# Spreading the rows of u on the chip instead of through HBM, in a two-layer graph attention kernel

### Which function is being tuned?

```python
def _L0_gnn_ref(h, adj, a):                  # h = x: 8192 x 64, adj: 8192 x 8192 of 0 and 1
    e = h @ a[:D, :] + (h @ a[D:, :]).T      # u of the row's node + v of the column's node
    e = jnp.where(e > 0, e, 0.2 * e)
    attention = softmax(jnp.where(adj > 0, e, MASK_VAL), axis=1)
    return relu(attention @ h)

def _L1_gnn_ref(x, adj_matrix, W, a):
    h = x @ W
    e = leaky_relu((h @ a1)[:, None] + (h @ a2)[None, :], 0.01)
    e = jnp.where(adj_matrix > 0, e, MASK_FILL)
    return elu(softmax(e, axis=1) @ h)

x = _layernorm(x + _L0_gnn_ref(x, adj, L0_gnn_a))
x = _layernorm(x + _L1_gnn_ref(x, adj, L1_gnn_W, L1_gnn_a))
```

### Which lines change?

The rows of u of groups 1 to 7 and of layer 1 no longer go through HBM. GpSimd multiplies the identity by u (128 x 1024, fp32) between its loads; TensorE multiplies ones with that diagonal in two halves, in one PSUM bank; ScalarE copies each half back over the diagonal. The transpose of u, its store, layer 1's store and the eight reads go away.

```diff
+ROWS_MADE = (1, 2, 3, 0, 4, 5, 6, 7)
+SPREAD = {(0, 17): (1, 0), (0, 20): (1, 1), (2, 23): (0, 0), (2, 26): (0, 1)}
+COPY_ROW = {(0, 22): (1, 0), (0, 25): (1, 1), (2, 28): (0, 0), (2, 31): (0, 1)}
+for _g in range(1, GROUPS - 1):
+    SPREAD |= {(_g, 8): (_g + 1, 0), (_g, 11): (_g + 1, 1)}
+    COPY_ROW |= {(_g, 13): (_g + 1, 0), (_g, 16): (_g + 1, 1)}
...
+            def diagonal(g):
+                u = own_uv[:, :, 0] if g == 0 else uv[:, of_group(g), 0]
+                pool.tensor_tensor(row_of(g).rearrange("p (b n) -> p b n", b=GB),
+                                   ident[:, :].unsqueeze(1).to_broadcast([P, GB, P]),
+                                   u.unsqueeze(2).to_broadcast([P, GB, P]), ALU.mult).then_inc(diagonal_made, 1)
...
+                if c == 5:
+                    pool.wait_ge(u_by_node, 1)
+                    diagonal(1)
                 for n in loads_after.get(c, ()):
+                    pass_of, place = divmod(n - ADJ_SLOTS, BATCHES)
+                    if 1 <= pass_of < GROUPS - 1 and place == 2:
+                        pool.wait_ge(u_by_node, 2)
+                        pool.wait_ge(sign_ready, LAST[PASS_OF["rows", pass_of - 1]] + 1)
+                        diagonal(pass_of + 1)
+                    if pass_of == 2 and place == 8:
+                        pool.wait_ge(h_copied, 2)
+                        diagonal(0)
                     load(n)
...
-            sp.wait_ge(u_ready, 1)
-            sp.dma_start(u_dram[GN:N].rearrange("(b p) -> b p", p=P), u_by_block[GB:BLOCKS, :]).then_inc(u_stored, 16)
-            sp.wait_ge(u_stored, 16)
-            load_row(1, 1, u_loaded[1])
             for g in range(GROUPS):
-                if 1 <= g < GROUPS - 1:
-                    sp.wait_ge(sign_ready, LAST[PASS_OF["rows", g - 1]] + 1)
-                    load_row((g + 1) % U_SLOTS, g + 1, u_loaded[(g + 1) % U_SLOTS])
                 if g >= 1:
                     sp.wait_ge(rows_ready, g)
                 sp.dma_start(x_res[:, :, :], x_rows[:, of_group(g), :]).then_inc(res_loaded, 16)
-                if g == 1:
-                    sp.wait_ge(h_copied, 2)
-                    store_by_node(own_uv[:, :, 0], u1_stored)
-                    sp.wait_ge(u1_stored, 16)
-                    load_row(U_SLOTS, 0, u1_loaded)
...
+            def spread(g, half):
+                pe.wait_ge(diagonal_made, ROWS_MADE.index(g) + 1)
+                if half == 1:
+                    pe.wait_ge(row_made, 2 * ROWS_MADE.index(g) + 1)
...
+                nc.tensor.matmul(acc[:, OTHER, :], ones[:, :], row_of(g)[:, half * BANK:(half + 1) * BANK],
+                                 start=True, stop=True).then_inc(row_spread, 1)
...
+                if kind == "rows" and (g, s) in COPY_ROW:
+                    row, half = COPY_ROW[g, s]
+                    act.wait_ge(row_spread, 2 * ROWS_MADE.index(row) + half + 1)
+                    nc.scalar.copy(row_of(row)[:, half * BANK:(half + 1) * BANK], acc[:, OTHER, :]).then_inc(row_made, 1)
```

More of the change, by code:

```diff
@@ L93 @@
 WEIGHTS, NORM, KEEP_NORM, BOUND = 1, 4, 8, 15
-NODE_U, TRANSPOSE_U, KEEP_U, NODE_SUM, SUM_NODES = (9, 12), 15, 17, (5, 16), 22
+NODE_U, NODE_SUM, SUM_NODES = (9, 12), (5, 16), 27
+ROWS_MADE = (1, 2, 3, 0, 4, 5, 6, 7)
[4 more added lines that the diff above has]
+    COPY_ROW |= {(_g, 13): (_g + 1, 0), (_g, 16): (_g + 1, 1)}
 ROW_EXPONENTS, ROW_EXPS = 24, 31
@@ L97, with build @@
 OWN_SCALE = (15, 16)
-def build(nc, x_rows, adj_t, a0_row, a1, w, w_t, u_dram, out):
+def build(nc, x_rows, adj_t, a0_row, a1, w, w_t, out):
     ctx = ExitStack()
@@ L122, in build @@
         u_rows = sb("u_rows", [P, U_SLOTS + 1, GN])
-        u_by_block = sb("u_by_block", [BLOCKS, P])
         u1_row = u_rows[:, U_SLOTS, :]
@@ L180, in build @@
         v_products = sem("v_products")
-        u_stored, u1_stored, u1_loaded = sem("u_stored"), sem("u1_stored"), sem("u1_loaded")
-        u_loaded = [sem(f"u_loaded{i}") for i in range(U_SLOTS)]
+        diagonal_made, row_spread, row_made = sem("diagonal_made"), sem("row_spread"), sem("row_made")
         ident_made, ones_made = sem("ident_made"), sem("ones_made")
@@ L185, in build @@
         bound_in, product_made, u_by_node = sem("bound_in"), sem("product_made"), sem("u_by_node")
-        own_u_ready, u_transposed, u_ready = sem("own_u_ready"), sem("u_transposed"), sem("u_ready")
+        own_u_ready, sum_kept = sem("own_u_ready"), sem("sum_kept")
         v_ready, stat_in, stat_out = sem("v_ready"), sem("stat_in"), sem("stat_out")
@@ L258, in uv_of, with row_of @@
             return own_uv[:, :, :] if k == 0 else other_uv[:, k % OWN_GROUPS, :, :]
+        def row_of(g):
+            return u1_row if g == 0 else u_rows[:, g % U_SLOTS, :]
         def in_final(t):
@@ L485, in project @@
                 ins.then_inc(h_made, 1)
+            def spread(g, half):
+                pe.wait_ge(diagonal_made, ROWS_MADE.index(g) + 1)
+                if half == 1:
+                    pe.wait_ge(row_made, 2 * ROWS_MADE.index(g) + 1)
+                elif g == 1:
+                    pe.wait_ge(bound_in, 1)
+                elif g == 2:
+                    pe.wait_ge(sum_kept, 1)
+                nc.tensor.matmul(acc[:, OTHER, :], ones[:, :], row_of(g)[:, half * BANK:(half + 1) * BANK],
+                                 start=True, stop=True).then_inc(row_spread, 1)
             def sum_nodes(layer):
@@ L503, in _ @@
                     if s == TRANSPOSE:
+                        pe.wait_ge(row_made, 2 * (ROWS_MADE.index(min(g + 1, GROUPS - 1)) + 1))
+                        if g >= 2:
+                            pe.wait_ge(h_copied, 2 * (g - 1))
                         transpose(g - 1)
@@ L523, in _ @@
                         .then_inc(norm_made, 1)
[L524 to L528, removed]
                 if t in JOINED:
@@ L532, in _ @@
                     step(t)
+                if kind == "rows" and (g, s) in SPREAD:
+                    row, half = SPREAD[g, s]
+                    if half == 0 and g >= 1:
+                        pe.wait_ge(h_copied, 2 * (g - 1 + (row == 0)))
+                    spread(row, half)
                 if n == 0 and s == SUM_NODES:
-                    pe.wait_ge(u_ready, 1)
+                    pe.wait_ge(row_made, 2)
                     sum_nodes(0)
@@ L557, in sign @@
                         else:
-                            act.wait_ge(u_loaded[g % U_SLOTS], 16 * ((g + 1) // U_SLOTS))
+                            act.wait_ge(row_made, 2 * (ROWS_MADE.index(g) + 1))
                         act.wait_ge(v_ready, len(X_PARTS))
                     else:
-                        act.wait_ge(u1_loaded, 16)
+                        act.wait_ge(row_made, 2 * (ROWS_MADE.index(0) + 1))
                 if kind == "own" and s % GROUP_STEPS == 0:
@@ L657, in _ @@
             y, o = num[:, :, 0:F], tmp[:, :, 0:F]
-            def keep_u():
-                dve.wait_ge(u_transposed, 1)
-                nc.vector.tensor_copy(u_by_block[:, :], acc[0:BLOCKS, OTHER, 0:P]).then_inc(u_ready, 1)
             def make_minus(t):
@@ L880, in keep_sum @@
                 dve.wait_ge(sum_made, layer + 1)
-                link(nc.vector.tensor_copy(sums[layer][:, :], acc[:, OTHER, 0:FE]))
+                nc.vector.tensor_copy(sums[layer][:, :], acc[:, OTHER, 0:FE]).then_inc(sum_kept, 1)
+                dve.wait_ge(sum_kept, layer + 1)
             nc.vector.memset(ones[:, :], 1.0)
@@ L967, in _ @@
                         nc.vector.reduce_sum(uv[:, blocks, 0], product_u[:, blocks, :], AX.X).then_inc(u_by_node, 1)
-                    if s == KEEP_U:
-                        keep_u()
                     if s in NODE_SUM:
@@ L1125 @@
     by_name = dict(zip(in_maps[0], args))
-    u_dram = nc.dram_tensor("u_dram", (N,), FP32, kind="Internal").ap()
     out = nc.dram_tensor("out", (P, GB, F), FP32, kind="ExternalOutput").ap()
-    build(nc, *(by_name[name] for name in ("x_rows", "adj_t", "a0_row", "a1", "w", "w_t")), u_dram, out)
+    build(nc, *(by_name[name] for name in ("x_rows", "adj_t", "a0_row", "a1", "w", "w_t")), out)
     results = run_bass_kernel_spmd(nc, in_maps, core_ids=list(range(CORES))).results
```

### What did one profiled run look like?

How to read it: one execution, slowest core, us unless ns; L and a number is a source line. 1 busy time by engine, 2 the same in 40 slices (tenths; PEclk the granted TensorE clock), 3 DMA queues, 4 the chain that set the end, 5 groups by cost and what they waited for, 6 DMA issues and landing times.

```text
span 918.5 us, 21673 instructions; the slowest of 8 cores (908.6 to 918.5 us)
## 1 busy us (share of the span) xinstructions
PE 729.3 (79%) x9388; PEld 702.0 (76%) x9388; DVE 607.0 (66%) x1101; ACT 643.7 (70%) x637; POOL 115.7 (13%) x179
## 2 busy tenths in 40 slices
PE   1598678876576887998777888998777888998983
PEld 0498668776566777998777878998777788998973
DVE  4999546555445457794656457785656467885897
ACT  2777647765365676998767677997766777997740
POOL 3864300000000000010000000010000000010010
PEclk9799989999888999999999999999999999999997
DMA  7999999999999999999999999999999999999400
GB/s 120 76 85 86 102 104 81 97 83 58 61 67 115 94 86 97 87 93 88 91 94 92 89 87 101 88 93 88 98 87 94 87 87 87 88 92 87 44 1 12
DMA packets 23956, 77.31 MB, mean 84 GB/s; under 512 B 4862, under 2 KB 5046, under 8 KB 23734
## 3 DMA queue, kind: packets, MB, share of 16 engines
q0 software_dynamic: 18432, 67.12, 89.6%
q1 hardware_dynamic: 5206, 8.75, 4.1%
q10 hardware_dynamic: 224, 0.07, 0.1%
HBM read 276.96 MB, written 0.29 MB: 302 GB/s over the span
## 4 chain that ended last, share of the span: by engine, by line
DMA 59%; DVE 13%; PE 8%; ACT 7%; another core or an unknown queue 5%; issue 5%; POOL 1%; SPq 0%; DVEq 0%; POOLq 0%
DMA adj_sb<-adj_t 55%; PE acc L455 8%; ACT minus_sb L570 7%; DVE plus_sb L679 4%; DMA own_adj<-adj_t 3%; DVE minus_sb L672 2%; DMA adj_sb<-x_rows 2%; POOL stage L249 0%; DVE w_pair L957 0%; DVE plus L858 0%; DVE sum_part L973 0%; POOL plus L335 0%; DVE plus L701 0%; DVE stage L694 0%
## 5 line engine op out<-in xcount | busy, mean ns | idle before, releaser
L570 ACT ACTIVATE minus_sb<-u_rows,uv 128x1024 int8<-128x1024 f32 x512 | 555.4, 1140 | 180.4 <-PE acc L455 167.3
L455 PE MATMUL acc<-plus,plus_sb 128*128 128x195 bf16 x4480 | 442.3, 252 | 148.7 <-DVE plus_sb L679 146.3
L455 PEld LDWEIGHTS acc<-plus,plus_sb 128*128 128x128 fp8e4 x4480 | 386.2, 99 | 169.5 <-issue 163.2
L672 DVE TENSOR_TENSOR minus_sb<-minus_sb,adj_sb 128x1024 int16<-128x1024 int16 x224 | 153.9, 689 | 245.7 <-DMA adj_sb<-adj_t 236.6
L455 PE MATMUL acc<-minus,minus_sb 128*128 128x130 f16 x4544 | 315.6, 222 | 0.0
L455 PEld LDWEIGHTS acc<-minus,minus_sb 128*128 128x128 fp8e4 x4544 | 289.3, 99 | 0.6
L679 DVE TENSOR_TENSOR plus_sb<-adj_sb,minus_sb 128x1024 int16<-128x1024 int16 x224 | 153.0, 685 | 5.6 <-PE acc L455 5.6
L305 POOL DMA_DIRECT2D adj_sb<-adj_t x112 | 59.1, 529 | 669.0 <-DVE plus_sb L679 635.5
L672 DVE TENSOR_TENSOR minus_sb<-minus_sb,own_adj 128x1024 int16<-128x1024 int16 x60 | 43.7, 734 | 21.7 <-DMA own_adj<-adj_t 15.8
L570 ACT ACTIVATE minus_sb<-u_rows,other_uv 128x1024 int8<-128x1024 f32 x48 | 51.3, 1141 | 7.2 <-PE acc L455 7.0
L679 DVE TENSOR_TENSOR plus_sb<-own_adj,minus_sb 128x1024 int16<-128x1024 int16 x56 | 39.2, 700 | 3.9 <-PE acc L455 3.9
(11 more groups left out here) (168 smaller groups left out, 340.9 us busy)
## 6 DMA issues: line engine op xcount, KB each, us to landing
adj_sb<-adj_t POOLq DMA_DIRECT2D x112, 512.0 KB, 43.0
own_adj<-adj_t POOLq DMA_DIRECT2D x16, 512.0 KB, 28.7
u_rows<-u_dram SPq DMA_DIRECT2D x8, 512.0 KB, 14.0
x_res<-x_rows SPq DMA_DIRECT2D x8, 256.0 KB, 13.6
adj_sb<-x_rows SPq DMA_DIRECT2D x1, 1024.0 KB, 17.1
adj_sb<-x_rows SPq DMA_DIRECT2D x1, 768.0 KB, 11.0
adj_sb<-x_rows SPq DMA_DIRECT2D x1, 256.0 KB, 8.1
out<-stage SPq DMA_DIRECT2D x1, 256.0 KB, 3.0
```

What stands on the lines that cost most here:

```text
L455: ins = nc.tensor.matmul(acc[:, bank + b // per_bank, place:place + cols], masks[:, j, (block + b) * P:(block + b + 1) * P], parts[:, firs ...
L570: ins = nc.scalar.activation(minus_slot(t)[:, j, :], row, ACT.Sign, bias=v)
L672: tt(signs, signs, adjacency(t), ALU.bitwise_and).then_inc(minus_made, 1)
```

### What were the times without the change?

| | before |
|---|---|
| time, median of 3 | 917.98 us (917.07 to 921.82) |
| profiled execution | 920.35 us, span 918.5 us on its slowest core (core 6) |
| busy share of the span | PE 79%, PEld 76%, DVE 66%, ACT 70%, POOL 13% |
| chain that ended last | DMA 59%, DVE 13%, PE 8%, ACT 7% |
| 150 to 250 us | PE 69.88 us busy of 100, DMA share 1.02, 76 GB/s |
| 450 to 550 us | PE 79.00 us busy of 100, DMA share 1.02, 91 GB/s |
| 750 to 840 us | PE 85.13 us busy of 90, DMA share 1.02, 88 GB/s |
| 840 to 890 us | PE 43.16 us busy of 50, DMA share 0.39, 37 GB/s |
| reads of u rows issued by SP at | 95.6, 120.2, 275.4 (two), 347.4, 451.7, 554.1, 656.6 us |
| layer 1's u stored by SP, issued at | 205.84 us |

### Faster or slower?

The edit saved 4.3% of the run time.

The kernel after takes 880.88 us (median of 4, 877.38 to 882.25), against 918.38 us of the kernel before on the same chip (917.07 to 921.82). The ratio is 0.9574, with a 95% interval of 0.9552 to 0.9595: about 39 us faster.

The account below looks back on a forecast made before the run. The adjacency stream through full DMA engines was taken to bound the kernel. Store (about 20 us) and reads (20 to 25) give back 40 to 45 us, less 2 to 5 of added work; forecast 876 us, range 862 to 896.

Parts of the forecast that it names:

- that term: Layer 1's store of u, 4 KB, slows the adjacency stream in three slices; removing it gives back about 20 us.
- the pace: From about 90 to 840 us the kernel runs at the adjacency stream's rate, some 88 GB/s with nothing else queued.
- The prediction's way to be slower: Adjacency rate set by HBM, nothing comes back; each diagonal holds the next load 2.6 us: 939 us; chance of slower 0.04.
- the term of the reads: Eight reads of rows, 512 KB each, go away: 2.5 to 3.2 us a row, 20 to 25 us in all.
- The added work: GpSimd's diagonals, TensorE's products and ScalarE's copies: 2 to 5 us reach the end, as pass 0's feature products are delayed.

### Why was the prediction right, and where it was not?

**The main cause.** The larger part of the gain is a store that is no longer made: u of layer 1, 4 KB, written to HBM as 1024 pieces of 4 bytes beside a full adjacency stream. With that store alone put back into the changed kernel, and nobody waiting for it before the end, the kernel took 901.3 us; with 4 KB stored in eight pieces of 512 bytes at the same point and to the same place it took 881.99 us. So the store in small pieces cost 19.3 us of the 39. The prediction had put the store at about 20 us, from the three slices before in which the rate fell to 58 to 67 GB/s, and that term held. The Trainium skill, DMA: Bandwidth & Descriptors, Specifications, wants transfers of at least 512 bytes for line rate and says that smaller ones are done as a read, a change and a write. The two stores agree, 901.3 us with 4 bytes and 881.99 us with 512; how the engines do it inside isn't seen in these runs.

**What bounds the kernel.** The prediction took the adjacency stream for the pace, with every other engine waiting for it. This held before and after: the DMA share is 1.02 in each of nine stretches from 90 to 810 us of the changed kernel, and VectorE still waits for the loads:

```profile
DVE minus_sb L696 <- DMA adj_sb<-adj_t: 186.1, 70, 6.3
```

(the waits of the changed kernel: us in total, times, longest). Near the stream's end TensorE is nearly full as well, 58.88 us busy of the 60 from 750 to 810 us; before, it was 40.25 of the 40.5 us from 784 to 824.5. The prediction's way to be slower, a stream that runs at the same rate whatever else is queued, so that nothing comes back, fell with the 39 us that came back.

**The step that failed: the size of the term of the reads.** The prediction gave the eight reads 2.5 to 3.2 us each, 20 to 25 us in all. It read this off bytes that land and off a queue's busy time: while a row landed, the rate rose from 88 to about 121 GB/s, so the row counted as paid for in part only, and its queue took 3.2% of 100 us. Of the 0.67 MB that this queue moved there the row is 0.52, which makes 2.5 us of the 3.2, so the upper end was too high already by the prediction's own line. With eight such reads alone added, to a kernel in which no row is made, the time went from 881.29 to 896.58 us: 15.3 us, or 1.9 us a row. The page shows what was overlooked: the core reads 272.76 MB of HBM and lands 73.10 MB, since each adjacency entry shrinks from four bytes to one on its way. By bytes of HBM a row is a quarter of a load, not as large as one, and 0.52 MB at the 335 GB/s that the adjacency reads is an estimated 1.6 us, 12.5 us for eight. This is nearer to the 15.3 us than the prediction was. The rate read over the whole span fits as well: 310 GB/s with the eight reads and 310 GB/s in the changed kernel, though the one read 4.20 MB more. That bytes read are what limits the stream is argued from these figures; whether HBM or the DMA engines' reading of it sets the limit, no run here shows.

**The added work.** The prediction let 2 to 5 us of it reach the end. With diagonals, spreads and copies left out the kernel took 881.29 us, against 880.88 us with them, so none of it was seen; the spread of the runs is some 3 to 5 us, so 2 us cannot be ruled out. The first diagonal, which the prediction expected to delay pass 0, does hold up GpSimd: it issued load 12 of the adjacency (counted from 0) 22.1 us after load 8, and 19.7 us after it without the diagonal. At load 127, the last, nothing of that was left (786.3 and 786.1 us). The sizes were right or too high: GpSimd's diagonal was put at 2.6 us and took 2.05, and the spreads were put at 3.4 us a row and took 2.2. There is room for them: TensorE still waits 100.3 us for masks, and ScalarE 122.2 us for TensorE. The other half of the prediction's way to be slower, each diagonal holding back the next load by 2.6 us, did not come about either: of the eight buffers for loads the others go on filling while GpSimd makes a diagonal, and the DMA share stays at 1.02 in those stretches.

**The sum.** 19.3 us of store and 15.3 us of reads are 34.6 us of the measured 39 (0.0426 of 918 us). The other 4 to 5 us are not assigned. They do not show at the first store, 28 KB of u by block at 87 us: the kernel with the eight reads has no such store, yet its load 32 is issued at 188.3 us, and that of the kernel before at 187.7 us (medians of the eight cores). Some of the rest may lie with the small store: from load 32 to 47 the kernel before takes 119.5 us and the kernel with the reads alone 97.2, so 22.3 us go with the store there, where the kernels with 4 KB in small and in large pieces differ by 19.1 us (113.5 and 94.4). But such medians differ by some 3 us between kernels that load alike, and the intervals of the ratios are 0.2 to 0.4% wide to either side, so the rest stays open.

The predicted 876 us lay 5 us under the measured 880.88 and inside the stated range, in part by luck. The reads were put 5 to 10 us too high, the unassigned 4 to 5 us were not in the sum, and 2 to 5 us were charged for added work that was not seen. Nor is 876 the middle of these terms: 40 to 45 us back, less 2 to 5 us, is some 39 us, or 879 us; 876 leaves the added work out.

### What carries over to other kernels?

Where the DMA engines are full, look for slices in which the landed rate falls while their share stays at full. Here a store of 4 KB in pieces of 4 bytes cost a full stream 19.3 us though it moved next to nothing, and 4 KB in runs of 512 bytes cost nothing that could be seen. Price a transfer beside a converting stream by the bytes read from HBM too, not only by what lands: for the eight reads that gave 12.5 us and the landed bytes 20 to 25, with 15.3 measured. Work on engines that wait for that stream may be free, and should be tested by leaving it out.

### What was not expected of the hardware?

While the small store ran, its queue's 1036 packets took 1.9% of the engines' time in 70 us, but the adjacency landed 4.42 MB in that time instead of the 5.83 beside a store in eight pieces, 24% less: the cost shows in the packets of the other queue, 0.91 us in place of 0.70, and not in its own. And 16 more fp32 products of 128x512 on TensorE, 16 copies with 29.9 us of waiting on ScalarE and eight diagonals on GpSimd left no mark on the time beyond the spread of the runs.
